# Feed-forward on TensorE: the narrow products into the main channels as three single passes of split parts, after the third main product

**Profiler page.** How to read it: one execution, slowest core, us unless ns; L and a number is a source line. 1 busy time by engine, 2 the same in 40 slices (tenths; PEclk the granted TensorE clock), 3 DMA queues, 4 the chain that set the end, 5 groups by cost and what they waited for, 6 DMA issues and landing times. The chain is left out here.

```text
span 1483.7 us, 30658 instructions
## 1 busy us (share of the span) xinstructions
PE 1341.8 (90%) x8813; PEld 1165.0 (79%) x8813; DVE 930.9 (63%) x2025; ACT 900.5 (61%) x1956; POOL 558.1 (38%) x1394
## 2 busy tenths in 40 slices
PE   4998877884599999999999999999999999799893
PEld 3776666674599999999999999999999988455451
DVE  1222222222488878878887887887888777566661
ACT  1222222221477777777777777777777767567661
POOL 0000000000055555555555555555555556522222
PEclk9999999997799999999999999999999999899996
DMA  9999999969423433333433333333333222100000
GB/s 353 425 422 426 424 426 425 425 266 236 92 80 98 84 82 94 94 81 84 97 82 79 96 82 81 95 86 82 89 96 79 81 55 56 35 8 8 8 3 4
DMA packets 87269, 219.64 MB, mean 148 GB/s; under 512 B 20598, under 2 KB 33538, under 8 KB 75330
## 3 DMA queue, kind: packets, MB, share of 16 engines
q1 hardware_dynamic: 77690, 190.33, 40.5%
q10 hardware_dynamic: 4160, 27.27, 4.4%
q0 software_dynamic: 5376, 1.52, 0.6%
HBM read 147.77 MB, written 72.68 MB: 149 GB/s over the span
## 5 line engine op out<-in xcount | busy, mean ns | idle before, releaser
L589 PE MATMUL ps_k<-sphi,Glo 128*128 128x256 f32 x1024 | 292.2, 285 | 0.0
L588 PE MATMUL ps_k<-splo,Ghi 128*128 128x256 f32 x1024 | 291.0, 284 | 0.0
L587 PE MATMUL ps_k<-sphi,Ghi 128*128 128x256 f32 x1024 | 288.6, 282 | 0.0
L218 PE MATMUL s1b<-pg,cg 128*128 128x256 f32 x1024 | 241.3, 395 | 47.2 <-DVE cg L190 46.1
L218 PEld LDWEIGHTS s1b<-pg,cg 128*128 128x128 f32 x1024 | 199.4, 197 | 91.6 <-issue 29.6
L190 DVE TENSOR_TENSOR cg<-xg,se 128x1024 f32<-128x1024 f32 x64 | 78.4, 1225 | 228.6 <-DMA pg<-in_pct_dram 216.5
L1196 POOL TENSOR_SCALAR ve<-var 128x2 f32<-128x2 f32 x64 | 13.9, 217 | 523.6 <-ACT squares L911 523.5
L587 PEld LDWEIGHTS ps_k<-sphi,Ghi 128*128 128x128 f32 x1024 | 194.7, 190 | 2.4
L588 PEld LDWEIGHTS ps_k<-splo,Ghi 128*128 128x128 f32 x1024 | 193.0, 189 | 2.7
L589 PEld LDWEIGHTS ps_k<-sphi,Glo 128*128 128x128 f32 x1024 | 193.8, 189 | 0.0
L273 ACT COPY stage<-s1b 128x512 f32<-128x512 f32 x104 | 60.8, 585 | 169.9 <-PE s1b L218 167.3
(11 more groups left out here) (171 smaller groups left out, 3162.1 us busy)
## 6 DMA issues: line engine op xcount, KB each, us to landing
pg<-in_pct_dram SPq DMA_DIRECT2D x64, 1024.0 KB, 26.0
xg<-in_xs_dram SPq DMA_DIRECT2D x64, 512.0 KB, 23.7
out_dram<-o SPq DMA_DIRECT2D x64, 512.0 KB
xt<-spec SPq DMA_DIRECT2D x60, 512.0 KB
spec<-stage ACTq DMA_DIRECT2D x52, 512.0 KB, 8.1
rrow<-rs SPq DMA_DIRECT2D x64, 128.0 KB
spec<-hold SPq DMA_DIRECT2D x2, 2880.0 KB, 24.9
recs<-rec SPq DMA_DIRECT2D x16, 160.0 KB, 11.6
```

Of the source, the lines that this page charges most:

```text
L218: last = nc.tensor.matmul(bank[at * PARTS + part][:, m % 2, :], cg[:, b % SETS, m * 2 + h, :], pg[:, b, m * 2 + h, :], start=(h == 0), sto ...
L587: nc.tensor.matmul(out_ap, whi, mhi, start=(j == 0), stop=False)
L588: nc.tensor.matmul(out_ap, whi, mlo, start=False, stop=False)
L589: last = nc.tensor.matmul(out_ap, wlo, mhi, start=False, stop=(j == n - 1))
```

**Old kernel.**

| what | value |
|---|---|
| time, median of 3 | 1478.48 us |
| profiled execution | 1485.5 us, span 1483.7 us |
| PE busy | 1341.8 us (90%) |
| DVE busy | 930.9 us (63%) |
| ACT busy | 900.5 us (61%) |
| POOL busy | 558.1 us (38%) |
| PE, 1300 to 1350 us | 49.34 of 50 us busy, granted clock 1.00 |
| ACT, DVE, same stretch | 36.17 and 33.80 of 50 us busy |

**Reference program.**

```python
# tokenizer: Legendre sums, then an inverse real FFT
h = irfft(einsum('nlm,mlk->nkm', coeff * sqrt_eig, pct), n=512)      # 64 x 256 x 512
# attention in a band of 12, on layernorm(h)
h = h + attention(layernorm(h), K, temperature, bias)
# feed-forward on x = layernorm(h); only tokens with both marks >= 0.5 get something added
h = zeros(B, S, 8, 160); fill 5 features from x
for i in range(7):
    h = einsum('bspd,ed->bspe', h, W[i]) + b[i]      # 160 channels
    if i < 6: h = relu(h)
res_lo, res_hi = clip(round(h[..., 0:2, 2]), 0, 15)
out = x + 2 * one_hot(res) * mask        # at channels 128:160
```

**Modification.** The narrow products from the rest tile into the main tiles take split weights (`Mhi`, `Mlo`, made once beside the others) and the split activations, in three passes. They come after the main products of tiles 0, 1 and 2, and wait for the split of the rest tile. Tiles 0, 1 and 2 are then released together and tile 3 after its main product. The scrap output `squares` is BF16, which makes room.

```diff
+        Mhi = sb("Mhi", [P, MID, P], F32R)
+        Mlo = sb("Mlo", [P, MID, P], F32R)
...
-        squares = sb("squares", [P, 2, TILES, NLON])
+        squares = sb("squares", [P, 2, TILES, NLON], BF16)
...
                 def main_from_rest(g, stop):
 
                     at = slice(32 * g, 32 * g + 32)
-                    return nc.tensor.matmul(ps_main[g][:, :], W5[at, w, 0:P], act_f[at, src, 4],
-                                            start=not stop, stop=stop)
+                    nc.tensor.matmul(ps_main[g][:, :], Mhi[at, w, :], act_hi[at, src, 4], start=not stop, stop=False)
+                    nc.tensor.matmul(ps_main[g][:, :], Mhi[at, w, :], act_lo[at, src, 4], start=False, stop=False)
+                    return nc.tensor.matmul(ps_main[g][:, :], Mlo[at, w, :], act_hi[at, src, 4],
+                                            start=False, stop=stop)
...
-                main(0, True)
-                main(1, True)
+                for g in range(3):
+                    main(g, True)
                 pe.wait_ge(act_relu, s * (TILES5 * LAYERS) + TILES5 * L)
-                for g in range(2):
+                split_ready(4)
+                for g in range(3):
                     main_from_rest(g, True).then_inc(pe_layer, 1)
-                for g in range(2, 4):
-                    main_from_rest(g, False)
-                for g in range(2, 4):
-                    main(g, False).then_inc(pe_layer, 1)
+                main_from_rest(3, False)
+                main(3, False).then_inc(pe_layer, 1)
...
+                    nc.scalar.copy(Mhi[:, :, :], W5[:, :, 0:P]).then_inc(weight_hi, 1)
...
+                nc.vector.tensor_tensor(Mlo[:, :, :], W5[:, :, 0:P], Mhi[:, :, :].bitcast(F32),
+                                        ALU.subtract).then_inc(weight_lo, 1)
```

More of the change, by code:

```diff
@@ L762, in slot @@
                     pe.wait_ge(ffn_loaded, 16 * len(ffn_consts))
-                    pe.wait_ge(weight_lo, 4)
+                    pe.wait_ge(weight_lo, 5)
                     features_T(0)
@@ L986, in split_weights @@
             def split_weights():
-                dve.wait_ge(weight_hi, 2)
+                dve.wait_ge(weight_hi, 3)
                 nc.vector.tensor_tensor(W1r[:, :, :], const.W1f[:, :, :], W1h[:, :, :].bitcast(F32),
@@ L991, in split_weights @@
                                         ALU.subtract).then_inc(weight_lo, 1)
+                nc.vector.tensor_tensor(Mlo[:, :, :], W5[:, :, 0:P], Mhi[:, :, :].bitcast(F32),
+                                        ALU.subtract).then_inc(weight_lo, 1)
                 dve.wait_ge(weight_lo, 1)
                 nc.vector.tensor_scalar(W1r[:, :, :], W1r[:, :, :], const.sel[:, 1:2], None, ALU.mult).then_inc(weight_lo, 1)
-                dve.wait_ge(weight_lo, 3)
+                dve.wait_ge(weight_lo, 4)
                 nc.vector.scalar_tensor_tensor(
```

**After the run.** New time over old: 1.0078, so slower.

The changed kernel took 1492.69 us (median of 4 runs, 1488.28 to 1493.57) against 1479.07 us before: ratio 1.0078, interval 1.0053 to 1.0103. Measured once more on another occasion it took 1488.12 us (6 runs) against 1478.92 us, ratio 1.0061, interval 1.0045 to 1.0078. It is slower by 9 to 14 us, on the forecast side and inside the forecast range; the forecast change was 7.5 us.

The account below looks back on a forecast made before the run. TensorE was taken as the limit, only just, with the split wait closing a longer ScalarE and VectorE loop. About 1.4 us a step, 7 us in five steps, plus some 0.7 us once for preparation, gave 1486 us, range 1477 to 1494.

Parts of the forecast that it names:

- TensorE is the limit only just, and a second loop lies beside it: Feed-forward layers: TensorE takes 5.92 us block to block; waiting for the split makes the ScalarE and VectorE loop 6.46 us.
- The strips of the narrow products run side by side in the new form: Narrow block: four row strips run in parallel; otherwise twelve passes take 2.6 us and the time is well above 1495 us.
- The three passes save 0.3 to 0.4 us a layer: Narrow block on TensorE: two double passes of 1.07 us in all become three single passes, about 0.7 us.
- the strongest way to the other side: Earlier relus and better ScalarE and VectorE overlap keep TensorE the limit; 0.35 us saved in each of 25 layers, 1470 us.
- The third main product, moved ahead of the block, only fills time: Layer shown: the main product put before the narrow block only fills TensorE's time up to about 1326.8.
- 1.4 us a step, 7 us in five steps: Whole kernel: summed net loss over the five layers of a step, and over five steps.
- the 1.2 us of the layers where the block already waited for the relu: Layers as at 1339.70: block starts some 1.2 us later, most regained where ScalarE waited for TensorE ending layer 5.
- The preparation costs 0.7 us: Once per kernel: the extra weight copy and subtraction cost some 0.7 us; BF16 squares change nothing.

**Why the prediction held, and where its sum was off.**

**TensorE is the limit only just, and a second loop lies beside it: right, and the main cause.** The change makes the block of narrow products, rest tile to main tiles, wait for the split of the rest tile. The forecast said that waiting for the split rest tile closes a loop from the first relu through ScalarE's relus and VectorE's cast and subtraction to the next narrow block. It gave 0.95 + 5.41 + 0.1 = 6.46 us a layer against 5.92; the trace after shows 0.99 + 5.41 + 0.06 = 6.46 us, with TensorE idle for 0.60 us ahead of the block. This wait is what makes the kernel slower: with the same three passes reading a tile whose split was long ready, and no wait for the rest tile's, the interval is 5.78 us and the kernel takes 1481.68 us against 1478.92 before (ratio 1.0008), where the changed kernel took 1488.12 us beside it (ratio 1.0061) and 1492.69 us in the first comparison. With the full float32 passes put back behind the same wait it still takes 1493.38 us. So the loss comes with the wait, and neither with the new form nor with the added instructions.

**The strips of the narrow products run side by side in the new form: right.** In kernel.py the three passes of the first strip stand before the first pass of the second, yet the trace shows the first passes of the four strips at 1318.47 to 1318.50, the second ones from 1318.80, the third ones from 1319.04. The block takes 0.92 us, where twelve passes in a row at 0.22 us would take 2.6. The Trainium skill, page "TensorE: Matmul & The Clock Gate", section "The mechanism", says that matmuls start and end strictly in program order; here strips in different rows of the array start out of the order in which kernel.py has them, and the measurement decides. In what order they end was not measured, as ends of matmuls are modelled.

**The three passes save 0.3 to 0.4 us a layer: the term that was mis-sized.** Three passes of 0.22 us were counted, 0.7 us for the block. Its length is 0.92 us against 1.07: the first pass has 0.33 us to the second, the second 0.24 us to the third, and the full-height product behind comes 0.35 us later. The kernel without the wait for the split gains 0.14 us a layer (5.78 against 5.92). For the same reason the strongest way to the other side, 1470 us, was out of reach: 25 layers of 0.14 us are 3.5 us.

**The third main product, moved ahead of the block, only fills time: right in layer 2, not in layer 5.** With the three passes and the wait kept, but the products in the order of before, layer 2 to 3 takes the same 6.46 us. Layer 5 to 1 takes 10.50 us instead of 9.82, as the relu of the rest tile there waits for TensorE, and the kernel took 1499.32 us, where the kernel before took 1481.47 on that occasion.

**1.4 us a step, 7 us in five steps: about the right size, by terms that partly differ.** The intervals without pauses add up to 36.0 us a step against 35.0, and with the last step the intervals give 5.4 us. The term that was too large is the 1.2 us of the layers where the block already waited for the relu: from layer 4 to 5 the cost is 0.5 us (6.42 against 5.91) and from layer 5 to 1 it is 0.24 us, while 0.13 to 0.16 us a layer are won where the features or the results are transposed. The 1.2 us were read at the block at 1339.70, and that block was late: it came 6.58 us after the one before it, behind a pause of ScalarE ahead of the cast of the features, which the trace before shows as

```profile
1334.57 1.06 ACT L791 CAST xin<-ps_k 64x512 fp32r<-64x512 f32 x2 [1.50 <-remote]
```

In the steps without this pause the interval is 5.91 us and the block waits for no relu. So the 7 us hold some luck.

**The preparation costs 0.7 us: not refuted.** With the preparation alone the kernel took 1480.55 us against 1478.92, 1.6 us more with an interval of -0.3 to 3.5 us. The traces don't show it either: outside the stretch from the first narrow block to the last, the spans of the profiled executions hold 1305.5 us before, 1306.1 with the preparation alone and 1304.3 to 1305.2 in the other five, which all have the preparation.

**What the sum left out.** 5.4 us and 1.6 us make 7.0 us, and 9.2 and 13.6 us were measured. The forecast counted nothing for pauses of ScalarE in layer 3, most of them ahead of the rest tile's relu, which come in every kernel of this study in some steps. In the trace before, a step without a pause has 1.5 us between the end of that relu (1296.42) and its block (1297.89), and the relu of a later step paused for 1.58 us:

```profile
1295.73 0.69 ACT L797 ACTIVATE act_f<-ps_av,fb 128x512 f32<-128x512 f32 x1
...
1297.89 0.70 PE L699 MATMUL ps_dft<-act_f,W 32*128 32x512 f32 x2
...
1368.32 0.69 ACT L797 ACTIVATE act_f<-ps_av,fb 128x512 f32<-128x512 f32 x1 [1.58 <-remote]
```

Its block came 7.06 us after the one before it, where the interval without a pause is 6.81: 0.25 us were paid. After, the relu paused for 3.19 us, cast and subtraction followed it, and the block came after 9.71 us where the interval without a pause is 6.65: 3.06 us were paid:

```profile
1369.58 0.69 ACT L800 ACTIVATE act_f<-ps_av,fb 128x512 f32<-128x512 f32 x1 [3.19 <-remote]
...
1370.30 0.43 DVE L954 CAST act_hi<-act_f 128x512 fp32r<-128x512 f32 x1 [2.97 <-ACT act_f L800]
1370.76 0.69 DVE L958 TENSOR_TENSOR act_lo<-act_f,act_hi 128x512 fp32r<-128x512 f32 x1
1371.51 0.50 PE L701 MATMUL ps_dft<-act_hi,Mhi 32*128 32x512 f32 x2 [2.97 <-DVE act_lo L958]
```

It is the same in the other steps with such pauses. Before, pauses of 1.53, 1.58 and 5.1 us (2.54 us, and a first relu that came 3.72 us after the block instead of 1.16) made the interval 0.20, 0.25 and 3.77 us longer, so 1.3 us vanished each time. After, pauses of 0.99, 3.19 and 3.12 us made it 0.84, 3.06 and 3.09 us longer. And it goes with the wait: with the three passes but no wait for the split, pauses of 3.48 us in one step made it 2.24 us longer; with the full float32 passes behind the wait, one of 1.18 us made it 1.05 us longer. The cast and the subtraction in the new loop have taken 1.2 us of the slack, which in four steps makes up to some 5 us, an estimate from these rows. A pause could cost more in the next interval too. In the trace after, TensorE stood idle for 3.00 us ahead of the block at 1410.67, the granted clock was 0.51 from 1411.00 to 1414.40, and the next block came 7.28 us later instead of 6.42. Before, the clock was 0.58 from 1409 to 1413, behind the longest interval, and the next one took 7.41 us instead of 5.91. After the 2.97 us idle ahead of 1371.51 the clock stayed at 1.00 and the interval at 6.42.

That the lost slack makes up the missing 2 to 7 us of the medians is argued and not shown: the traces show what a pause costs in either kernel, but not how many there are in the timed runs. Pauses differ between executions of one kernel, from none (6.65 and 6.66 us from layer 3 to 4 in two steps when the changed kernel was profiled once more) to over 3 us. The two profiled executions lie only 2.8 us apart (1485.5 and 1488.28 us), as that of the kernel before was slower than all its timed runs of that occasion, with an interval of 10.58 us, and that of the kernel after was the fastest of four. What ends the pauses, the trace calls only "remote"; no run changed it.

**What to carry to other kernels.**

When a product is rewritten to read a later form of its operand (a split, a cast) instead of the first one, write down the loop that the new wait closes and time it from start to start, even where TensorE is busy for 99% of the stretch (49.34 of 50 us before); here 0.14 us saved on TensorE was bought with 1.2 us more on a chain that had 0.6 us to spare (in layer 2 before, the relu of the rest tile ended at 1325.53 and the block came at 1326.11). Work moved ahead of a wait hides it only up to that work's length and does nothing for the loop itself, but look at each layer: the same order that does nothing in layer 2 is worth 0.7 us in layer 5, where ScalarE waits for TensorE. Count a small saving on TensorE with its ends, the change between strips and full height, and not in passes alone.

**What was not expected of the hardware.**

A block of three single passes in four strips of 32 rows is only 0.15 us shorter than one of two double passes (0.92 against 1.07 us). The double passes start 0.53 us apart (1320.19 and 1320.72 in the trace before), so two of them account for the whole block; the single ones start 0.24 us apart, but some 0.1 us each goes at the first (0.33 us to the second) and behind the last (0.35 us to the next product).

TensorE started the first passes of all four strips, within 0.03 us, before the second pass of the first strip, and the second passes before the third, against the order in kernel.py.

ScalarE pauses of 0.2 to 3.2 us, ended by nothing that the trace names, fall in layer 3 in every kernel of this study but not in every step: most of them ahead of the rest tile's relu, some ahead of the cast of the next step's features (1.50 us at 1334.57 before) and some ahead of another tile's relu (2.54 us at 1406.13 before).
